# Causal differential attention in one sandwich of layers: narrow maxima share a bank, GpSimd splits the negated maxima, attention and feed forward run in one block

**Profiler page.** The page is one execution under the profiler, slowest core; times in us unless marked ns, Lnnn a source line. Parts: engine busy times, 40 slices in busy tenths (PEclk is TensorE's granted clock), DMA queues, the critical chain, the costliest instruction groups (busy, mean ns, idle before and its releaser), DMA issues. The chain is left out here.

```text
span 3669.8 us, 117374 instructions
## 1 busy us (share of the span) xinstructions
PE 3236.7 (88%) x46878; PEld 2133.0 (58%) x46878; DVE 2740.7 (75%) x6822; ACT 2315.2 (63%) x4989; POOL 1700.1 (46%) x2994
## 2 busy tenths in 40 slices
PE   6997999999999999999999969999599969959940
PEld 4775455555555555555555537888467746647730
DVE  6875999999999999999999915666445458723348
ACT  4664577777777777777777746767445446524422
POOL 2511366666666666666666651111001026546642
PEclk9998999999999999999999979999799979979975
DMA  6888333333333333333333212221331133245558
GB/s 212 258 258 211 82 79 79 82 80 76 85 81 76 81 82 79 78 83 79 76 84 79 56 59 81 87 77 57 104 111 46 46 117 107 96 154 151 155 185 252
DMA packets 380537, 396.63 MB, mean 108 GB/s; under 512 B 121369, under 2 KB 294425, under 8 KB 377817
## 3 DMA queue, kind: packets, MB, share of 16 engines
q1 hardware_dynamic: 365688, 350.56, 34.1%
q0 software_dynamic: 13728, 37.77, 2.8%
q10 hardware_dynamic: 576, 0.79, 0.1%
HBM read 230.21 MB, written 157.15 MB: 106 GB/s over the span
## 5 line engine op out<-in xcount | busy, mean ns | idle before, releaser
L738 ACT ACTIVATE att_p<-att_st 128x512 f32<-128x512 f32 (+3 forms) x3072 | 1303.0, 494 | 462.0 <-PE att_st L642 449.0
L805 DVE TENSOR_REDUCE att_mcol<-att_ring 128x1 f32<-128x512 f32 (+3 forms) x3072 | 1477.1, 546 | 92.4 <-PE att_ring L642 75.9
L642 PE MATMUL att_ring<-att_ops 96*32 96x512 bf16 (+3 forms) x12288 | 907.3, 331 | 40.6 <-DMA att_va<-values 23.6
L642 PE MATMUL att_st<-att_ops 99*32 99x512 bf16 x12288 | 852.3, 326 | 9.1 <-ACT att_p L738 1.4
L687 PE MATMUL att_pv<-att_p,att_va 128*32 128x512 f32 (+3 forms) x6144 | 620.2, 485 | 1.3 <-ACT att_ot L724 0.6
L794 POOL TENSOR_SCALAR_AFFINE_SELECT att_p<-att_p 128x512 f32<-128x512 f32 x512 | 323.4, 638 | 525.0 <-ACT att_p L738 515.8
L642 PEld LDWEIGHTS att_ring<-att_ops 96*32 96x32 bf16 x12288 | 324.0, 97 | 321.4 <-DVE att_mcol L805 105.3
L642 PE MATMUL att_ring<-c_mask,c_identb 128*32 128x128 bf16 x8192 | 455.3, 221 | 0.0
L642 PEld LDWEIGHTS att_st<-att_ops 99*32 99x32 bf16 x12288 | 296.5, 96 | 243.0 <-ACT att_p L738 127.8
L642 PEld LDWEIGHTS att_ring<-c_mask,c_identb 128*32 128x32 bf16 x8192 | 223.2, 98 | 186.5 <-issue 94.4
L880 POOL TENSOR_TENSOR ffn_rstd<-ffn_var,c_neghalf 128x4 f32<-128x4 f32 x48 | 48.4, 1008 | 398.7 <-DVE ffn_var L1136 398.7
(11 more groups left out here) (285 smaller groups left out, 5957.0 us busy)
## 6 DMA issues: line engine op xcount, KB each, us to landing
att_ops<-parts SPq DMA_DIRECT2D x1524, 64.0 KB, 3.0
parts<-prj_pt SPq DMA_DIRECT2D x128, 384.0 KB, 4.1
moe_work<-moe_rows SPq DMA_DIRECT2D x79, 260.0 KB
values<-prj_vs SPq DMA_DIRECT2D x16, 1024.0 KB, 6.7
att_va<-values SPq DMA_DIRECT2D x64, 256.0 KB, 2.9
heads<-att_ofin SPq DMA_DIRECT2D x128, 128.0 KB, 2.7
ffn_os<-heads SPq DMA_DIRECT2D x16, 1024.0 KB, 4.9
moe_work<-x SPq DMA_DIRECT2D x32, 512.0 KB
```

Source lines behind the costliest of these rows:

```text
L642: ins = nc.tensor.matmul(out[row:row + VC], stationary[:, row:row + VC], moving, start=start, stop=stop, tile_position=(0, row))
L738: act.activation(pr[:, g % R, b, off:GN], stp[(t * NST + n) % NS][:, off:GN], ACT.Exp, scale=SCALE).then_inc(exp_done, 1)
L805: v.tensor_reduce(mcol[:, t % 2, c, col:col + 1], ring[k % NB][:, 0:min(GN, (i + 1) * P - c * GN)], AX.X, ALU.max).then_inc(ring_read, 1)
```

**Old kernel.**

| | before |
|---|---|
| median of three runs | 3674.73 us |
| the profiled execution: its own time, its span | 3671.53 us, 3669.8 us |
| busy over the span: PE, DVE, ACT, POOL | 88%, 75%, 63%, 46% |
| attention, steady stretch of 600 us: busy PE, DVE, ACT, POOL | 593.51, 569.02, 460.67, 400.02 us |
| maxima of VectorE in that stretch, all forms | 1036, of 48 to a pair |
| granted clock of TensorE there | 1.00 |
| last GpSimd work of attention begins | 2176.89 us |
| first load of heads for the feed forward issued | 2182.66 us |

**Computes.**

```python
x = x + layernorm(attn(layernorm(x)))      # touched
x = x + layernorm(ffn(layernorm(x)))       # touched
x = x + layernorm(conv(layernorm(x)))
x = x + layernorm(experts(layernorm(x)))

# attn, per head; q1, q2, k1, k2: 16 wide, v: 32 wide
s1 = (q1 @ k1.T) * scale;  s2 = (q2 @ k2.T) * scale
a1 = softmax(where(causal, s1, -inf));  a2 = softmax(where(causal, s2, -inf))
out = (a1 - lam * a2) @ v
scaled = (out - mean) * rsqrt(var + 1e-5) * (1 - LAM_INIT)
merged = all heads side by side            # 1024 x 512
return merged @ Wo

# ffn, ternary weights
return gelu(x @ W1.T + b1) @ W2.T + b2
```

**Modification.** Narrow score items, up to 256 columns wide, are put together: per head two items hold two chunks of 256 columns each, and one holds four of 128, each bank reduced by a single maximum with more than one output, so a pair has 38 items in place of 48. The columns computed stay the same. VectorE only negates the rows of maxima; the four operations that split them are GpSimd's, ahead of its fourth mask of a pair. The places of all pieces among the score slots are set anew. Attention and feed forward are built as sets of functions for each engine and run in one block; the feed forward's buffers for heads and x, and those of attention's last sums, are given memory that the other does not use, the first loads of the feed forward are issued before the last stores of attention, and GpSimd serves two of the feed forward's powers ahead of the last pair's second half. The functions inside `merge_and_ffn` are otherwise the same, one level further out.

```diff
-    ITEMS = [(a, mp, i, c) for a in range(2) for mp in range(2) for k in range(HB)
-             for i, c in ((HB + k, 0), (k, 0), (HB + k, 1))]
+    def items(a):
+        wide = [[(mp, i, c)] for mp in range(2) for i, c in ((4, 0), (5, 0), (6, 0), (2, 0), (6, 1), (7, 0), (3, 0), (7, 1))]
+        two = [[(mp, 1, 0), (mp, 5, 1)] for mp in range(2)]
+        four = [(mp, i, c) for mp in range(2) for i, c in ((0, 0), (4, 1))]
+        return wide[:2] + two[:1] + wide[2:8] + [four] + wide[8:10] + two[1:] + wide[10:]
+    ITEMS = [(a, item) for a in range(2) for item in items(a)]
     NI = len(ITEMS)
     NM = 4 * SB
     RING = [("max", n) for n in range(NI)]
-    for before, step in ((33, ("turn", 0)), (4, ("rows", 0)), (4, ("turn", 1))):
+    for before, step in ((2, ("rows", 0)), (3, ("turn", 1)), (27, ("turn", 0))):
         RING.insert(before, step)
-    RING_AT = [20, 20, 23, 25, 25, 25, 27, 27, 27, 30, 33, 35, 35, 36, 36, 38, 38, 38, 38, 38, 40, 41, 41, 43, 43, 46,
-               46, 46, 49, 50, 51, 51, 52, 53, 54, 55, 55, 57, 57, 58, 60, 61, 61, 62, 62, 64, 65, 65, 66, 67, 68]
-    PV_AT = [10, 13, 19, 22, 27, 30, 38, 38, 41, 44, 49, 51]
-    COPY_AT = [38, 54]
-    SCALE_AT = 2
+    RING_AT = [23, 24, 27, 27, 29, 29, 29, 31, 32, 34, 34, 34, 34, 36, 37, 37, 39, 42, 42, 45, 46, 46, 48, 49,
+               51, 51, 53, 54, 55, 55, 58, 59, 60, 61, 62, 63, 66, 66, 67, 67, 68]
+    PV_AT = [9, 16, 21, 24, 30, 34, 36, 37, 40, 43, 50, 53]
+    COPY_AT = [37, 54]
+    SCALE_AT, PARTS_AT = 2, 3
...
+        m, last = Mem(nc, ctx, "att"), Mem(nc, keep, "att")
+        rl = last.sb("rl", [P, HB, 4])
+        o12 = last.sb("o12", [P, 2, HB, 4, VR])
+        ofin = last.sb("ofin", [P, 2, SB, 2, VD])
+        od = last.sb("od", [P, 2, 2, HB, VD])
+        osum = last.sb("osum", [P, 2, 2, HB, VC // 2])
+        orms = last.sb("orms", [P, 2, HB])
...
-                a, mp, i, c = ITEMS[n]
+                a, item = ITEMS[n]
                 k, s = RING_NO["max", t, n], t % SL
                 if k >= NB:
                     pe.wait_ge(ring_read, k - NB + 1)
-                w, diag = min(GN, (i + 1) * P - c * GN), i // HB == c
-                ins = in_tiles(ring[k % NB][:, 0:w], ops[0:KR, s, a, mp, i * P:(i + 1) * P], ops[0:KR, s, a, 2 + mp, c * GN:c * GN + w], stop=not diag)
-                if diag:
-                    ins = in_tiles(ring[k % NB][:, w - P:w], C["identb"][:], C["mask"][:], start=False)
+                for x, (mp, i, c) in enumerate(item):
+                    w, diag = min(GN, (i + 1) * P - c * GN), i // HB == c
+                    ins = in_tiles(ring[k % NB][:, x * w:(x + 1) * w], ops[0:KR, s, a, mp, i * P:(i + 1) * P],
+                                   ops[0:KR, s, a, 2 + mp, c * GN:c * GN + w], stop=not diag)
+                    if diag:
+                        ins = in_tiles(ring[k % NB][:, (x + 1) * w - P:(x + 1) * w], C["identb"][:], C["mask"][:], start=False)
                 ins.then_inc(ring_ready, 1)
...
+            pe.wait_ge(ring_read, len(RING_NO))
...
+            steps, mc = Chain(pool, scaled), Chain(pool, mp_steps, 3)
+            def max_parts(t):
+                mc.turn(t)
+                pool.wait_ge(ring_read, RING_NO["rows", t, 0] + 1)
+                if t:
+                    pool.wait_ge(max_placed[(t - 1) % SL], PLACED * ((t - 1) // SL + 1))
+                mc.link(pool.tensor_copy(mpart[:, 0], mneg[:, 0]))
+                mc.link(pool.tensor_tensor(mneg[:, 1], mneg[:, 0], mpart[:, 0], ALU.subtract))
+                mc.link(pool.tensor_copy(mpart[:, 1], mneg[:, 1]))
+                pool.tensor_tensor(mpart[:, 2], mneg[:, 1], mpart[:, 1], ALU.subtract).then_inc(mp_ready, 1)
...
+            max_parts(0)
             for t in range(T + 2):
+                if t == T + 1:
+                    between()
...
+                    if n == PARTS_AT and t + 1 < T:
+                        max_parts(t + 1)
...
-            mc, nch = Chain(v, mp_steps, 3), Chain(v, norm_steps, 2)
+        def vector(v):
+            nch = Chain(v, norm_steps, 2)
             def reduce_item(t, n):
-                a, mp, i, c = ITEMS[n]
-                k, col = RING_NO["max", t, n], (2 * a + mp) * SB + i
+                a, item = ITEMS[n]
+                k = RING_NO["max", t, n]
+                mp, i, c = item[0]
+                w, h = min(GN, (i + 1) * P - c * GN), 2 * a + mp
+                to, of = mcol[:, t % 2].rearrange("p c (h i) -> p h c i", i=SB), ring[k % NB]
                 v.wait_ge(ring_ready, k + 1)
-                v.tensor_reduce(mcol[:, t % 2, c, col:col + 1], ring[k % NB][:, 0:min(GN, (i + 1) * P - c * GN)],
-                                AX.X, ALU.max).then_inc(ring_read, 1)
+                if len(item) == 1:
+                    ins = v.tensor_reduce(to[:, h, c, i % HB if c else i:(i % HB if c else i) + 1], of[:, 0:w], AX.X, ALU.max)
+                elif len(item) == 2:
+                    ins = v.tensor_reduce(to[:, h, :, i], of[:, 0:2 * w].rearrange("p (c n) -> p c n", c=2), AX.X, ALU.max)
+                else:
+                    ins = v.tensor_reduce(to[:, h:h + 2, :, i], of[:].rearrange("p (h c n) -> p h c n", h=2, c=2), AX.X, ALU.max)
+                ins.then_inc(ring_read, 1)
                 if n == NI - 1:
                     join_chunks(t, k)
             def join_chunks(t, k):
                 v.wait_ge(ring_read, k + 1)
-                one, two = (mcol[:, t % 2, c].rearrange("p (h i) -> p h i", i=SB)[:, :, HB:SB] for c in range(2))
+                one, two = (mcol[:, t % 2, c].rearrange("p (h i) -> p h i", i=SB)[:, :, at_:at_ + HB] for c, at_ in ((0, HB), (1, 0)))
                 v.tensor_tensor(one, one, two, ALU.max).then_inc(max_joined, 1)
-            def max_parts(t):
+            def max_row(t):
                 k = RING_NO["rows", t, 0]
-                mc.turn(t)
                 v.wait_ge(ring_ready, k + 1)
                 if t:
                     v.wait_ge(mp_ready, t)
                 v.tensor_scalar(mneg[:, 0], ring[k % NB][0:NM, 0:P], -1.0, None, ALU.mult).then_inc(ring_read, 1)
-                v.wait_ge(ring_read, k + 1)
-                if t:
-                    v.wait_ge(max_placed[(t - 1) % SL], PLACED * ((t - 1) // SL + 1))
-                mc.link(v.tensor_copy(mpart[:, 0], mneg[:, 0]))
-                mc.link(v.tensor_tensor(mneg[:, 1], mneg[:, 0], mpart[:, 0], ALU.subtract))
-                mc.link(v.tensor_copy(mpart[:, 1], mneg[:, 1]))
-                v.tensor_tensor(mpart[:, 2], mneg[:, 1], mpart[:, 1], ALU.subtract).then_inc(mp_ready, 1)
...
+def merge_and_ffn(nc, ctx, early, I, C, heads, x_in, x_out, batch_stored):
     HC = H * VD // P
     NTP = HC + EC
+    m = Mem(nc, ctx, "ffn")
+    os_, xs = early
...
+    def load_heads(sp, g):
+        batch_stored(sp, g // GB)
+        sp.dma_start(os_[:, g % 2].rearrange("p t n -> p (t n)"), heads[g]).then_inc(h_loaded[g % 2], 16)
+    def load_x(sp, g):
+        sp.dma_start(xs[:, g % 2], at(xg, g)).then_inc(x_loaded[g % 2], 16)
+    def load_first(sp):
+        for g in range(2):
+            load_heads(sp, g)
+            load_x(sp, g)
...
+    def gpsimd(pool, first, end):
+        for k, work in enumerate(power_order()):
+            if first <= k < end:
+                n = "abc".index(work)
+                power.serve(nc, pool, var[:, n], rstd[:, n], k)
...
+def attend_and_ffn(nc, I, C, parts, values, heads, x_in, x_out):
+    FIRST = 2
     with ExitStack() as ctx:
+        e = Mem(nc, ctx, "ffn")
+        early = e.sb("os", [P, 2, GT, H * VD]), e.sb("xs", [P, 2, GT, E])
+        att = attend(nc, ctx, I, C, parts, values, heads)
+        store_heads, batch_stored, pairs = att.more
+        ffn = merge_and_ffn(nc, ctx, early, I, C, heads, x_in, x_out, batch_stored)
+        load_first, load_next = ffn.more
+        ctx.callback(cleared, nc, att.mem, ffn.mem)
         block = ctx.enter_context(nc.Block())
         @block.sync
         def _(sp):
+            att.sync(sp)
+            load_first(sp)
+            store_heads(sp, pairs - 3)
+            store_heads(sp, pairs - 2)
+            load_next(sp, 2)
+            store_heads(sp, pairs - 1)
+            load_next(sp, 3)
+            ffn.sync(sp)
         @block.gpsimd
         def _(pool):
+            att.gpsimd(pool, lambda: ffn.gpsimd(pool, 0, FIRST))
+            ffn.gpsimd(pool, FIRST, len(power_order()))
         @block.tensor
         def _(pe):
+            att.tensor(pe)
+            ffn.tensor(pe)
         @block.scalar
         def _(act):
+            att.scalar(act)
+            ffn.scalar(act)
         @block.vector
         def _(v):
+            att.vector(v)
+            ffn.vector(v)
...
-            attend(nc, I, C, parts, values, heads)
-            merge_and_ffn(nc, I, C, heads, I["x"], x2)
+            attend_and_ffn(nc, I, C, parts, values, heads, I["x"], x2)
...
```

More of the change, by code:

```diff
@@ L6 @@
 import math
+from collections import namedtuple
 from contextlib import ExitStack
@@ L103, in wait_apart @@
```

(216 more changed lines are left out.)

297 lines of the change are left out of this document (86 added, 211 removed).

**Forecast.** TensorE was taken to set attention's pace, with VectorE close behind. 45 us from attention's pairs and 27 from the seam, 72 us off 3674.7, gave 3603 us, with 3576 to 3640 in 8 of 10 cases.

**Effect.** Change in run time: -1.5%.

| | before | changed |
|---|---|---|
| median | 3675.24 us (8 runs) | 3623.37 us (7 runs, 3604.05 to 3627.39) |
| ratio to before | | 0.9847, 95% interval 0.9826 to 0.9869 |
| the profiled execution: its own time, its span | 3671.53 us, 3669.8 us | 3618.26 us, 3616.3 us |
| a pair of attention, mean of 48 | 27.73 us | 27.07 us |
| attention's last copy of value sums starts | 2155.4 us | 2118.0 us |

The kernel is 1.5% faster. The time of a pair is the distance between ScalarE's first copies of value sums, from one pair to the next; the mean is over the first 48 such distances. Of the 53.5 us between the two spans, attention gives 37.4 and the seam 29.1; 9.7 are lost again in the first steps of the convolution and 5.3 ahead of the experts. The remaining 2 us are small differences of either sign.

A forecast was written before the change was run, and what follows sets the result against it.

The forecast's parts named there:

- TensorE sets the pace and its streaming is a floor: Mid-attention: TensorE, busy 593.5 of 600 us, streams about 26.5 of a pair's 27.8 us; at most 1.25 can come back.
- Credit of 0.7 us of the 1.25 above the floor, 45 us in all: Attention: of at most 1.25 us a pair that can come back, 0.7 is credited, over 64 pairs 45 us.
- VectorE's relief as the reason: Attention: VectorE falls from 26.3 to about 23.8 us a pair and rarely holds a ring bank when TensorE wants it.
- GpSimd's splitting late among its masks as the way to slower: Attention: rows reach the scores 1.5 us late every pair, 64 pairs lose 96 us, time 3744 us; slower given 0.05.
- The seam between attention and feed forward, 27 us: Between attention and feed forward: TensorE idles 30.9 us until its first head transposes; one block saves 27 us.

**Why the prediction held, and where its sum was off.**

The prediction was 3603 us, 72 us less, in a range of 3576 to 3640 us; measured were 3623.4 us, 52 us less. Direction and range held; the sum was 20 us too large.

- **TensorE sets the pace and its streaming is a floor: right.** The prediction reckoned with 26.5 us a pair (one pair of heads) of pure streaming; the usual distances between the starts of TensorE's single instructions give 26.7. The pair fell from 27.73 to 27.07 us, and the steady pair of no kernel here came under 26.9.
- **Credit of 0.7 us of the 1.25 above the floor, 45 us in all: nearly right, and in part by luck.** No row stood behind the share of 0.7. Most pairs of the changed kernel take 26.9 to 27.0 us, 0.77 less than before. Ten of 63 take 0.3 to 2.0 us more, and TensorE waits ten times, 5.5 us in all between 400 and 2100 us, for the DMA that places the rows of maxima, which now come from GpSimd. Attention as a whole gave 37.4 us.
- **VectorE's relief as the reason: incomplete.** The step was that ten fewer maxima take 1.5 us and the splitting 1.1 us a pair off VectorE, from 26.3 to 23.8 us, and that it then rarely holds a bank of the ring when TensorE wants it. VectorE fell to 24.9 us. The splitting was 1.0 us, but the maxima gave only some 0.4: the records of neighbouring maxima overlap by about 65 ns, so that one maximum less saves less than its fixed part of 148 ns. The banks did come free: TensorE's losses ahead of maxima's scores (the distances between the starts of its instructions beyond the usual ones) fell from 10.8 to 0.8 us of 600. What failed is the step from a less busy VectorE to a faster TensorE. With narrow maxima sharing banks and the splitting on GpSimd, but all work at its old places in TensorE's order, those losses fell as far, to 0.6 us, and a pair still took 27.90 us, no less than before, because products then lost 10.3 us for 1.0 and second scores 11.4 for 7.3. **The main cause of attention's gain is that the places of all work in TensorE's order were set together with the two reliefs**; then products lose 1.2 us of 600 and second scores 3.5, and the pair takes 27.07 us. With the old places of products and copies alone it took 28.93 us, and with the splitting back on VectorE 27.51, which keeps a third of the gain. Narrow maxima in banks of their own at the new places gave 29.14 us, and 30.15 with the splitting on VectorE too, but these two bunch the narrow items more than the kernel before did, so they do not tell what new places alone could give.
- **GpSimd's splitting late among its masks as the way to slower: the mechanism is real.** With the splitting ahead of the fourth mask at the old places, products lost 9 to 12 us more of 600. With it behind that mask, scores waited 20.9 us of 600 for the placed rows, about 1 us a pair, and the kernel was 0.7% slower than before. In the changed kernel, products do not wait and the placing is late only in some pairs.
- **The seam between attention and feed forward, 27 us: right where it stands.** TensorE's idle time there fell from 30.87 to 1.82 us; with two blocks again it was 30.81 us. At the end of the kernel, undoing it cost only 14.5 us by the medians and 19 by the ratios.
- **What was missing: the stages behind.** The prediction carried both gains to the end unchanged. The convolution's first steps took 49.2 us instead of 39.5, at a granted clock of 0.56 instead of 0.76, and 5.3 us more went ahead of the experts. These 15 us and the 8 that attention gave less than forecast, less the 2 that the seam gave more, are the miss of 20 to within a us or two. Both fastest runs of the changed kernel (3604.05 and 3608.61 us) had a mean granted clock of 0.951 to 0.952, all others 0.946 to 0.947 and 3618 us or more. They were not profiled, so that they are the ones with the short start of the convolution is likely and not shown.

Why the clock came back later is not settled. TensorE idled for 25.6 us ahead of the convolution before and 27.1 us after, at the low clock, and the code there is the same. From the convolution's first matmul to the rise of the clock it took 15.0 us before and 33.3 us after. Of the seven other kernels with the one block, all with 27.0 to 27.2 us of idle time, two took 10.8 and 10.9 us and five 37.3 to 37.7. So neither that idle time nor the one block by itself decides it. The 5.3 us ahead of the experts are not explained either.

**What to carry to other kernels.**

In a software pipeline (work of several pairs overlapped in a fixed order) where one engine works strictly in a written order, the sum of another engine's busy time does not tell what a relief is worth: ask at each place which bank, mask or DMA is the last to arrive, and set the order anew with the relief, because nearly the same relief at the old places here (40 maxima a pair for 38) only moved the wait. Moving a serial chain to an idler engine delays whatever stood behind it there. And when distances are measured in a trace, take single instructions: a merged row shows only the shape of its first. And where stages follow one another on a barrier, overlapping the seam gave the idle time of the bounding engine almost in full at that place (29 of 31 us); how much of it reaches the end is to be measured (here 14 to 19 us of the whole kernel's time).

**What the runs showed of the hardware.**

- One VectorE maximum over a 512-column bank costs the same for one, two or four outputs (683, 683, 688 ns), so a full bank is the cheaper way: four of 128 columns took 1.1 us singly by their mean of 281 ns. Busy time saves less, since neighbouring records overlap.
- The splitting's two-input subtraction took 421 ns on GpSimd for 280 on VectorE, the one-input casts 281 for about 215. The Trainium skill, GPSIMD Engine Reference, section 4.1, calls two-input work there about two times slower and one-input work roughly at line rate; at 32 x 128 elements the trace shows 1.5 and 1.3 times.
- The clock at the convolution's begin has two forms. First normalised rows to first copied result took 39.5 us in the kernel before and 41.0 with two blocks; of the eight profiled kernels with one block it was 40.5 and 40.7 us in two and 47.9 to 49.2 in six. The gates ran at 3.58 us each at 1.2 GHz and 2.01 at 2.4. The Trainium skill, TensorE: Matmul & The Clock Gate, section "What's actually happening", says that the point at which the clock rises varies from run to run and puts the cost of it below 1% of a typical kernel; 8 to 10 us of 3620 agree with the second. The first is not shown here for one and the same kernel, as each was profiled once.
